# Two expert FFNs around an attention: one pass of norms and choices for all tokens, then gather, first and second products by quarters of the expert sets, with weights fetched into unused parts of the large tile

## What was changed

Both FFNs are rearranged. The first stage only norms, turns, scores and chooses; the copies of all 16 blocks stay in `xlb` (32 KB of each partition instead of 8). The choices are turned to token order in `ptok` by ScalarE. Then come, for each of the four expert sets, a gather (32 tiles, each of four matmuls of 128 columns against a block-wise one-hot `bd`), the first products and the second products, in an order that alternates sets. Each set has a quarter of X of its own; while a quarter is not yet in use, it takes the weights of other sets. The weights are fetched by set, many of them during the first stage. The gather and the second products share four PSUM banks, emptied in turn by ACT and DVE. For f = 1 the projection weights go into X as soon as the last head's first products are through, and the projection has two pairs of banks. The selection masks of sets 0 and 1 are made inside the second products of set 3, those of sets 2 and 3 behind it. The weights of head 0 come in four half transfers, at blocks 8 to 11 of the combining stage, instead of two whole ones at block 7.

```diff
+REGION = [3, 1, 2, 0]
+AT_DISPATCH = [0, 1, 3, 6]
+AT_SECOND = [2, 4, 5, 7]
...
...
         xa = sb(t1, "xa", [128, 4096], F32)
         t1.close()
-        f2s = sb(p1, "f2s", [128, 8192], BF16)
+        f1x = sb(p1, "f1x", [128, 8192], BF16)
         xlnT = sb(t1, "xlnT", [128, 4096], F32)
         t1.close()
+        inner = sb(t1, "inner", [128, 4096], BF16)
+        f2x = sb(t1, "f2x", [128, 4096], BF16)
...
-        r1.close()
-        inner = sb(r1, "inner", [128, 8192], BF16, side="right")
-        xlb = sb(r1, "xlb", [128, 4096], BF16, side="right")
-        f1s = sb(r1, "f1s", [128, 4096], BF16, side="right")
+        xlb = sb(r1, "xlb", [128, 16384], BF16, side="right")
...
-        def f1_slot(k):
-            t = f1s if k % 4 < 2 else xlb
-            return t[:, 2048 * (k % 2): 2048 * (k % 2 + 1)]
-        def f2_slot(i):
-            return f2s[:, 4096 * (i % 2): 4096 * (i % 2 + 1)]
-        X5 = X[:].rearrange("p (i c e g) -> p i c e g", i=4, c=8, e=128)
+        def f1_at(s):
+            return [X[:, 16384: 24576], X[:, 40960: 49152], f1x[:], f1x[:]][s]
+        def f2_at(s, dh):
+            if s == 3:
+                return xlb[:, 0: 4096] if dh else f2x[:]
+            o = [32768, 0, 8192][s] + 4096 * dh
+            return X[:, o: o + 4096]
+        wp_sb = X[:, 0: 8192]
+        def gathered(s):
+            return X[:, 16384 * REGION[s]: 16384 * (REGION[s] + 1)]
         def expert_out(s, n, dh):
...
+            return gathered(s)[:, 1024 * n + 512 * dh: 1024 * n + 512 * (dh + 1)]
+        def at_w(f, pos, r):
+            return 256 * f + 32 * pos + r
+        def w_evacuated(w):
+            return (v_w if w % 2 else a_w), w // 2 + 1
...
+            def load_f1(s):
+                e.dma_start(f1_at(s).rearrange("p (k n) -> p k n", k=4),
+                            f1[4 * s: 4 * (s + 1)].rearrange("k p n -> p k n")
+                            ).then_inc(s_f1[s], 16)
+            def load_f2(s, dh):
+                e.dma_start(f2_at(s, dh).rearrange("p (b d) -> p b d", b=8),
...
+            if f == 1:
+                e.wait_ge(p_m, 16 * H)
+                e.dma_start(wp_sb.rearrange("p (c d) -> p c d", c=8),
+                            wp.rearrange("(c p) d -> p c d", p=128)).then_inc(s_wp, 16)
+            load_f1(0)
+            if f == 1:
+                e.wait_ge(p_s, SCORES[NSTEP])
             norm(0)
             for n in range(16):
-                m = 16 * f + n
...
+                e.wait_ge(g_ap, 16 * f + n + 1)
+                e.tensor_copy(xlb[:, 1024 * n: 1024 * (n + 1)],
                               slot(xa_use(f, 0, n))).then_inc(g_ca, 1)
+                if n in (1, 3):
+                    load_f2(0, n // 2)
+                if n == 6:
+                    load_f1(1)
+                if n == 10:
+                    if f == 1:
+                        e.wait_ge(p_av, NSTEP)
+                        e.wait_ge(p_sa, H)
+                        e.wait_ge(v_nat, 16 * H)
+                    load_f2(1 if f == 0 else 2, 0)
+                    load_f2(1 if f == 0 else 2, 1)
+            e.wait_ge(p_lg, 4 * (f + 1))
+            e.memset(inner[:], 0.0).then_inc(g_z, 1)
             if f == 1:
                 e.wait_ge(p_pj, 16)
-                e.memset(inner[:], 0.0).then_inc(g_z, 1)
+            load_f2(2 if f == 0 else 1, 0)
+            load_f2(2 if f == 0 else 1, 1)
             e.wait_ge(p_t, 32 * (f + 1))
             e.wait_ge(g_ca, 16 * (f + 1))
-            load_f2(0)
-            e.wait_ge(p_di, 128 * (f + 1))
-            for k in range(2, 8):
-                load_f1(k)
-            load_f2(1)
-            for s in range(1, 4):
-                if s < 3:
-                    for k in range(4 * s + 4, 4 * s + 8):
-                        load_f1(k)
-                load_f2(2 * s)
-                load_f2(2 * s + 1)
+            load_f1(2)
+            load_f2(3, 0)
+            e.wait_ge(p_f1, 16 * f + 12)
+            load_f1(3)
+            e.wait_ge(p_w, at_w(f, AT_DISPATCH[3], 32))
+            load_f2(3, 1)
...
-                if f == 0 and n == 7:
-                    head_weights(e, 0)
+                if f == 0 and 8 <= n < 12:
+                    first_weights(e, n - 8)
+        def first_weights(e, i):
+            e.wait_ge(p_cb, 16)
+            to, of, c = [(wq_sb, wqT, 0), (wk_sb, wkT, 0), (wq_sb, wqT, 4), (wk_sb, wkT, 4)][i]
+            e.dma_start(to[:, 1024 * c: 1024 * (c + 4)].rearrange("p (c i) -> p c i", c=4),
+                        of[0].rearrange("(c p) i -> p c i", p=128)[:, c: c + 4, :]
...
-            def project(n, cs=range(8)):
-                if n > 0 and cs[0] == 0:
-                    e.wait_ge(v_pa, n)
-                for c in cs:
+            def project(n):
+                if n > 1:
+                    e.wait_ge(v_pa, n - 1)
+                for c in range(8):
...
...
-                        e.wait_ge(*di_evacuated(f, r - len(banks)))
-                    e.matmul(pbank(banks[r % len(banks)]),
-                             xlb[:, 1024 * (n % 4) + 128 * c: 1024 * (n % 4) + 128 * (c + 1)],
-                             bd[:, 512 * (n % 2): 512 * (n % 2 + 1)],
-                             start=True, stop=True).then_inc(p_di, 1)
+            def dispatch(s):
+                for t in range(4):
+                    e.wait_ge(v_bd, 16 * f + 4 * s + t + 1)
+                    if s == 0:
+                        e.wait_ge(g_ca, 16 * f + 4 * t + 4)
+                    for c in range(8):
+                        w = at_w(f, AT_DISPATCH[s], 8 * t + c)
+                        if w >= 4:
+                            e.wait_ge(*w_evacuated(w - 4))
+                        for b in range(4):
+                            n = 4 * t + b
+                            i = e.matmul(bank(w % 4, 128, 128 * b),
...
+                                         bd[:, 512 * t + 128 * b: 512 * t + 128 * (b + 1)],
+                                         start=True, stop=True)
+                        i.then_inc(p_w, 1)
             if f == 1:
-                project(0)
-                project(1)
-                project(2)
-            for n in range(20):
-                if n < 16:
-                    tokens(n)
-                if f == 1 and n < 4:
+                for n in range(3):
+                    project(n)
+            for n in range(16):
+                tokens(n)
+                if f == 1 and n + 3 < 16:
                     project(n + 3)
...
                     logits(n // 4)
...
             def first(s):
+                e.wait_ge(a_w, at_w(f, AT_DISPATCH[s], 32) // 2)
+                e.wait_ge(v_w, at_w(f, AT_DISPATCH[s], 32) // 2)
+                e.wait_ge(s_f1[s], 16 * (f + 1))
                 for k in range(4 * s, 4 * s + 4):
-                    e.wait_ge(s_f1[k % 4], 16 * (4 * f + k // 4 + 1))
                     if k >= 2:
                         e.wait_ge(a_in, 16 * f + k - 1)
                         e.wait_ge(v_in, 16 * f + k - 1)
                     for h in range(2):
-                        es = 8 * k + 4 * h
+                        es = 8 * (k % 4) + 4 * h
                         for c in range(8):
-                            i = e.matmul(bank(4 + k % 2, 256, 256 * h),
-                                         f1_slot(k)[:, 256 * c + 128 * h: 256 * c + 128 * (h + 1)],
-                                         X5[:, :, c, es: es + 4, :],
+                            o = 2048 * (k % 4) + 256 * c + 128 * h
+                            i = e.matmul(bank(4 + k % 2, 256, 256 * h), f1_at(s)[:, o: o + 128],
+                                         gathered(s)[:, 2048 * c + 64 * es: 2048 * c + 64 * es + 256],
                                          start=(c == 0), stop=(c == 7))
                     i.then_inc(p_f1, 1)
...
-                             start=True, stop=True).then_inc(p_sel, 1)
+            def select(s, t):
+                m = [2 * t + s, 8 + 2 * t + s - 2][s // 2]
...
-                    i2 = 2 * s + dh
-                    e.wait_ge(s_f2[i2 % 2], 16 * (4 * f + i2 // 2 + 1))
+                    e.wait_ge(s_f2[2 * s + dh], 16 * (f + 1))
                     for n in range(16):
-                        r = 32 * s + 16 * dh + n
-                        if r >= 4:
-                            e.wait_ge(*f2_evacuated(f, r - 4))
+                        w = at_w(f, AT_SECOND[s], 16 * dh + n)
+                        e.wait_ge(*w_evacuated(w - 4))
...
-                                                 512 * (r % 4): 512 * (r % 4 + 1)],
-                                             inner[:, o: o + 32],
-                                             f2_slot(i2)[:, b: b + 512],
+                                                 512 * (w % 4): 512 * (w % 4 + 1)],
+                                             inner[:, b + 32 * n: b + 32 * n + 32],
+                                             f2_at(s, dh)[:, b: b + 512],
...
+                        i.then_inc(p_w, 1)
```

(201 more changed lines are left out.)

135 lines of the change are left out of this document (43 added, 92 removed).

## What the kernel has to compute

```python
def ffn(x, controller, f1, bias, f2):            # t = 32 tokens of a group, 64 groups in a sequence
    grouped = x.reshape(B, g, 32, d)
    logits = einsum('bgtd,des->bgtes', grouped, controller) + tie     # e = 32 experts, s = 4 sets
    perm = (logits == max(logits, axis=-3, keepdims=True))            # one token for each expert and set
    dispatched = einsum('bgtd,bgtes->bgesd', grouped, perm)
    inner = relu(einsum('bgesd,desf->bgesf', dispatched, f1) + bias)  # f = 32
    intermediate = einsum('bgesf,esfd->bgesd', inner, f2)
    return einsum('bgesd,bgtes->bgtd', intermediate, perm)

x = x + 0.5 * ffn(layernorm(x), ...)
x = x + attention(layernorm(x), ...)             # 16 heads with full-width keys and queries, causal
x = x + 0.5 * ffn(layernorm(x), ...)
```

## Baseline

| | |
|---|---|
| timed, median of 3 | 3685.9 us |
| the 3 times | 3433.33, 3728.17, 3685.9 us |
| the profiled execution's own time | 3418.5 us |
| its span (slowest core) | 3417.0 us |
| spans of the 8 cores | 3391.8 to 3417.0 us |
| granted clock, mean of each core | 0.965 to 0.969 |
| PE busy | 3076.2 us, 90% |
| DVE, ACT, POOL busy | 45%, 38%, 11% |
| first TensorE instruction of head 0's products (L824) in the chain | at 428 us |

### Profiler output for the unedited kernel

How to read it: one execution, slowest core, us unless ns; L and a number is a source line. 1 busy time by engine, 2 the same in 40 slices (tenths; PEclk the granted TensorE clock), 3 DMA queues, 4 the chain that set the end, 5 groups by cost and what they waited for, 6 DMA issues and landing times.

```text
span 3417.0 us, 57761 instructions; the slowest of 8 cores (3391.8 to 3417.0 us)
## 1 busy us (share of the span) xinstructions
PE 3076.2 (90%) x20688; PEld 1605.9 (47%) x20688; DVE 1524.8 (45%) x3693; ACT 1300.0 (38%) x2305; POOL 360.2 (11%) x495
## 2 busy tenths in 40 slices
PE   4786299999999999999999999999999999978777
PEld 2353145455545554555445454545454555443353
DVE  4566145353535352535353534444353535245455
ACT  2554224242433334333434343434242424333442
POOL 3213210101010100000010101010101010002211
PEclk9798599999999999999999999999999999989899
DMA  3295672707061606252433426150707060023297
GB/s 97 54 139 150 148 108 38 111 8 108 8 105 17 99 14 99 35 81 37 76 59 57 65 47 91 25 94 19 114 4 109 11 105 14 25 56 105 68 149 222
DMA packets 125572, 253.79 MB, mean 74 GB/s; under 512 B 16880, under 2 KB 35952, under 8 KB 125296
## 3 DMA queue, kind: packets, MB, share of 16 engines
q0 software_dynamic: 109968, 205.55, 37.2%
q1 hardware_dynamic: 15328, 44.54, 4.0%
HBM read 396.85 MB, written 25.17 MB: 124 GB/s over the span
## 4 chain that ended last, share of the span: by engine, by line
PE 82%; DMA 6%; DVE 4%; issue 4%; ACT 3%; POOL 1%; SPq 0%; DVEq 0%; ACTq 0%; POOLq 0%
PE psF L871 26%; PE psF L844 26%; PE psF L824 13%; PE psT L794 4%; PE psF L690 3%; DMA xa<-x 2%; PE psO L779 2%; PE psF L855 2%; PE psO L604 2%; ACT PT_sb L1252 2%; PE psF L628 1%; PE psF L659 1%; PE psF L577 1%; DMA xlb<-f 1%; DMA xa<-xs 1%
## 5 line engine op out<-in xcount | busy, mean ns | idle before, releaser
L871 PE MATMUL psF<-ln_fm,Q_sb 128*128 128x512 bf16 (+3 forms) x5120 | 1004.0, 347 | 19.8 <-ACT P_sb L1293 18.7
L844 PE MATMUL psF<-ln_fm,M_sb 128*128 128x512 bf16 x4096 | 886.7, 379 | 0.0
L871 PEld LDWEIGHTS psF<-ln_fm,Q_sb 128*128 128x128 bf16 x5120 | 464.6, 98 | 433.6 <-issue 36.9
L1275 ACT ACTIVATE Q_sb<-psF,u_sb 128x512 bf16<-128x512 f32 x512 | 351.9, 687 | 754.6 <-PE psF L844 514.8
L844 PEld LDWEIGHTS psF<-ln_fm,M_sb 128*128 128x128 bf16 x4096 | 400.5, 98 | 481.6
L1135 DVE TENSOR_REDUCE mxv<-psF 128x1 f32<-128x512 f32 (+2 forms) x234 | 237.6, 1030 | 651.3 <-PE psF L871 650.9
L1293 ACT ACTIVATE P_sb<-psF,nmx 128x1024 bf16<-128x1024 f32 (+7 forms) x384 | 330.2, 863 | 366.6 <-DVE nmx L1150 311.9
L824 PE MATMUL psF<-wk_sb,wq_sb 128*128 128x512 bf16 x2048 | 452.0, 380 | 0.5 <-DVE c_sb L1092 0.5
L1252 ACT ACTIVATE PT_sb<-psT 128x1024 bf16<-128x1024 bf16 (+7 forms) x384 | 297.4, 774 | 363.5 <-PE psT L794 363.5
L524 POOL DMA_DIRECT2D nat<-wkqv x256 | 136.0, 541 | 2006.1 <-DVE nat L1058 2003.9
L824 PEld LDWEIGHTS psF<-wk_sb,wq_sb 128*128 128x128 bf16 x2048 | 197.0, 98 | 232.5 <-issue 2.8
(11 more groups left out here) (89 smaller groups left out, 2069.9 us busy)
## 6 DMA issues: line engine op xcount, KB each, us to landing
nat<-wkqv POOLq DMA_DIRECT2D x256, 256.0 KB, 7.7
wq_sb<-wqT POOLq DMA_DIRECT2D x16, 2048.0 KB, 20.1
wk_sb<-wkT POOLq DMA_DIRECT2D x16, 2048.0 KB, 32.0
f2s<-f POOLq DMA_DIRECT2D x16, 1024.0 KB, 9.8
xs<-xa SPq DMA_DIRECT2D x32, 512.0 KB, 3.5
xa<-x SPq DMA_DIRECT2D x16, 512.0 KB, 3.6
f1s<-f POOLq DMA_DIRECT2D x16, 512.0 KB, 12.8
xlb<-f POOLq DMA_DIRECT2D x16, 512.0 KB, 12.0
```

Source lines behind the costliest of these rows:

```text
L844: i = e.matmul(bank(b), M_sb[:, 1024 * c + 128 * jb: 1024 * c + 128 * (jb + 1)], ln2_fm[:, 2048 * c + 512 * ts: 2048 * c + 512 * (ts + 1)] ...
L871: i = e.matmul(bank(b, kw), Q_sb[:, 2048 * c + 128 * qb: 2048 * c + 128 * (qb + 1)], ln2_fm[:, 2048 * c + 512 * i2: 2048 * c + 512 * i2 + kw],
L1275: e.activation(Q_sb[:, 2048 * jb + 512 * ts: 2048 * jb + 512 * (ts + 1)], bank((FIRST["Q", h] + n) % 6), AF.Identity, bias=u_sb[:, 8 * (h ...
```

## Timing with the edit

Change in run time: -1.3%.

The changed kernel takes 3384.55 us (median of four, 3381.34 to 3389.25). Its ratio to the kernel before is 0.9868, interval 0.9843 to 0.9892; timed once more beside the last experiments it is 0.9897, interval 0.9863 to 0.9930. So it is 1.0 to 1.3% faster, where 2.4% was forecast. The forecast of 3597 us was scaled from a median of 3685.9 us, so it has to be read as the ratio 0.976.

What follows compares the result with a forecast made beforehand. It took the gathers and second products to be bound by copies, not TensorE; 16 us (first FFN), 8 (head 0's weights) and 57 (second FFN) made 81, 3418 to about 3337, scaled to 3597 us, range 3320 to 3650.

Steps and rivals of the forecast that it cites:

- The time is 3597 us: Whole kernel: the profiled 3418 us becomes about 3337, 2.4% less; scaled on the median, 3685.9 x 0.976 = 3597 us.
- The four gathers, the products and the handovers take 153 us, bound by the copies: Behind the first stage: 4 x 13 us of gathers, 61.5 second products, 34 first products, 6 handovers; combining begins near 263.
- the 6 for handovers: Between gathers and products behind the first stage: 6 us for handovers, within the 153 us sum.
- the 61.5 us: Second products of all sets: bound by the same copies as the gathers, 44.3 + 17.2 = 61.5 us.
- Without the gathers, the first stage of the first FFN ends at 110 us instead of 162: First FFN: the stage keeps turning, logits (32.0 us of TensorE) and norm-chain waits; its end is estimated at 110 us.
- Early weights end the wait for f1: First products: they waited 11.2 us for f1 in the first FFN; in the second FFN the f1 wait goes.
- Splitting head 0's weights gives 8 us: First combining stage: the split breaks up the 34.7 us wait for x; the bytes remain, so 8 us.
- The second FFN gains 57 us net: Second FFN: first stage ends near 3150 instead of 3247; gathers return as 52 us, the f1 wait goes; net 57 us.
- The gathers' term: First stage of the second FFN: it loses 54 us of gather matmuls.
- The wait for the weights: First stage of the second FFN: the 10.5 us wait for the projection weights is lost.
- the single banks: First stage of the second FFN: most of the 14.8 us for single banks is lost.
- Strongest way to end slower: First stage: weight transfers delay fetches of x, and two times 52 us of serial gathers follow: 3710 us; slower by over 2%: 0.10.

Runs made afterwards that it cites:

- the last experiments: Two runs on the changed kernel: projection and head-weight edits both undone, ratio 0.9960; choices behind the statistics plus early weights behind the first stage, ratio 0.9842.
- the first profile: First of two profiled executions of the changed kernel, which was later timed and profiled once more unchanged; own time 3389.3 us.

## Review

### Why the prediction had the direction right and the size wrong

The main cause of the measured outcome: the rearrangement takes the gathers out of the first stage of each FFN, but most of the time comes back behind the stage, where the gathers now run by themselves, bound by their copies. All times here are medians over the eight cores. In the first FFN the stage is over 31.4 us sooner and the part from there to combining takes 32.8 us more (150.3 instead of 117.5); in the second the stage is 56.1 us shorter and the part behind it takes 40.0 us more (153.9 instead of 113.9). The whole change is 1.0 to 1.3% faster, 29 us of the profiled span. The rest of the gain comes from transfers that were moved: splitting head 0's weights into four transfers gives 9 us (with the four issued together, combining to head 0 took 144.2 instead of 134.8 us), and fetching the projection's weights earlier gives 7 us (2627.1 instead of 2620.2 us with the late fetch). With these and the second pair of banks undone the kernel has the ratio 0.9960 (0.9943 to 0.9977) to the kernel before, against 0.9897 with them: by the times the moved parts carry somewhat more than half of the gain, by the profiled spans 12 of 29 us.

The forecast had 81 us: 16 from the first FFN, 8 from head 0's weights, 57 from the second FFN. The prediction, step by step:

- *The time is 3597 us.* The base was wrong: it was scaled from a median of 3685.9 us, while the kernel before takes 3417 to 3433 us. The 2.4% on that would have been 3335 to 3350 us; measured were 3384.6.
- *The four gathers, the products and the handovers take 153 us, bound by the copies.* Right: 150.3 us from the first gather to combining in the first FFN (128.3 to 278.6), and 154 in the second. The 64 copies of VectorE in the gathers took 0.687 us each, with 1.5 us idle before all of them. The parts were off by less than 5 us each: the gathers took 48 us instead of 52, the first products 32 instead of 34, the second products with the masks 69 instead of 61.5 and the 6 for handovers. In the 61.5 us the copies were not the only bound, though: 17.2 of them are VectorE waiting for TensorE's second products.
- *Without the gathers, the first stage of the first FFN ends at 110 us instead of 162.* This is the step that failed first. It ended at 128.3 us, so combining began at 278.6 us, as before (277.2), and the 16 us forecast there were not won. The 110 us were an estimate with only the logits' 32 us taken from a row. Two causes were shown. The weights of the experts now share the DMA engines with the first blocks of x: the first fetch of x took 16.3 to 17.6 us over the eight cores, before 4.9 to 6.3, and the first logits started at 42.2 instead of 32.5 us. With the weights issued behind the stage the fetch took 5.5 to 7.1 us, and the last logits started 12.7 us sooner. And VectorE waits for the logits before it makes the statistics of a later block, so that norm, turn and the slot of x wait as well; with the choices put behind the statistics the last logits started 6.3 us sooner. With both, they started 21.3 us sooner, the gathers at 107.0 us and combining at 263.5. The page "DMA: Bandwidth & Descriptors" of the Trainium skill says in its section "Rules for kernel authors" that spreading transfers over the issuing engines brings no bandwidth, as all run on the same 16 DMA engines and interleave; the trace agrees, as x is issued by SyncE and the weights by GpSimd, and the fetch of x on the slowest core fell from 17.6 to 6.1 us when the weights were away.
- *Early weights end the wait for f1.* The wait of 11 us did go, but not because the fetch was early: with all weights issued behind the first stage the first products still started 12.7 us behind the first gather, against 13.0. The first gather alone is long enough to cover the fetch. What the early fetches did save is 5.6 us later, in the second products of set 0 (15.9 instead of 21.5 us).
- *Splitting head 0's weights gives 8 us.* Right; 9.4 us with the other changes in place.
- *The second FFN gains 57 us net.* This is the largest miss, 39 of the 52 us by which the sum was too high: measured were 16.0 us up to combining and 7.0 us by the earlier start of the projection, less 4.7 us in the last combining. The step that failed is again the end of the first stage. The forecast let it end 97 us sooner, though its own terms (54 us of gathers, 10.5 of waiting for weights, most of 14.8 for single banks) give at most 79; measured were 63 (56.1 and 7.0). The gathers' term was right: with the other parts undone the stage was 54.5 us shorter. The wait for the weights was worth 7 us and not 10.5, and the single banks between 1 and 6 us and not most of 14.8. What comes back was right too: the gathers and products took 40 us more than before, against a forecast of 52 less the wait for f1.
- *Strongest way to end slower: weight transfers hold up x, and two times 52 us of gathers come on top, 3710 us.* The holding up was real and cost 12.7 us at the last logits, 9 us of span, too little to turn the sign. The 3710 us do not follow from the terms: two times 52 us on 3685.9 are 3790.

One pause was in no forecast. The selection masks of sets 2 and 3 are made behind the last second products. Between the last of these and combining 7 us pass on TensorE in each of the two FFNs, in which it runs ten short matmuls for the masks and waits for VectorE; before, 1.1 us passed. In the second, on the slowest cores, TensorE and then VectorE of the changed kernel, and TensorE of the kernel before (start, duration, what):

```profile
3320.20 1.91 PE L708 MATMUL psF<-xlb,inner 128*32 128x512 bf16 x32
...
3329.20 11.04 PE L755 MATMUL psF<-X,sel 128*128 128x512 bf16 x40
```

```profile
3321.79 1.28 DVE L1091 CAST X<-psF 128x512 bf16<-128x512 f32 x2
3322.99 7.25 DVE L1024 TENSOR_TENSOR sel<-psO,pmask 128x512 bf16<-128x512 f32 x10
3331.19 0.69 DVE L1067 SCALAR_TENSOR_TENSOR xa<-psF,xa 128x512 f32<-128x512 f32 x1 [0.95 <-PE psF L755]
```

```profile
3354.68 8.03 PE L690 MATMUL psF<-f2s,inner 128*32 128x512 bf16 x144
3363.77 8.58 PE L725 MATMUL psF<-X,sel 128*128 128x512 bf16 x39 [1.06 <-DVE X L1004]
```

L708 and L690 are second products, L755 and L725 the combining. This pause lies ahead of combining, so the 16.0 us are net of it. It does not explain the 4.7 us lost in the last combining. Those appear at its end: VectorE's last add ends 6.3 us behind TensorE's last matmul, before 1.5 us. Why is open.

### What to carry to other kernels

Work taken out of a stage shortens it only by what it added to the stage's own chain: follow that chain without the work before writing down an end time, fetch, statistics, norm, turn, and whatever an engine waits for in between. In a loop that looks ahead, put the operation that waits for the slowest producer behind the look-ahead work, not ahead of it; here that alone lowered the span by 15 us. Then ask where the work goes: here the two stages became 31 and 56 us shorter, and 33 and 40 us came back behind them. And an early fetch into free memory is no gain where something else already covers it, while it can delay the first data that the stage needs; here it saved 6 us and cost 13.

### What the runs showed of the hardware that I had not expected

The logits of the first stage got slower as the stage got emptier. The same 16 matmuls took 8.98 and 6.97 us for the second and third group before, and 10.19 and 8.68 us in the changed kernel, on the slowest cores; the medians over the cores are 7.7 and 7.1 us before, 9.8 and 9.9 us after. The stretches from 60 to 80 us (length, busy time and count of PE, PEld, DVE, ACT, POOL, then the granted clock, the busy share of the DMA engines and GB/s), first of the kernel before, then of the changed one:

```profile
60.00:80.00 20.00, 14.68 (x44) 7.01 (x44) 6.94 (x15) 7.42 (x16) 4.02 (x4) 0.83 0.18 59
```

```profile
60.00:80.00 20.00, 14.16 (x37) 8.19 (x38) 4.47 (x14) 5.14 (x14) 8.43 (x9) 0.66 0.60 139
```

The granted clock there was 0.66 instead of 0.83, a mean over the two levels of 1.2 and 2.4 GHz; over the eight cores it was 0.60 to 0.70 instead of 0.83 to 0.91. Even with both causes removed, the first three logits took 9.6 to 9.9 us and the clock was 0.66 from 40 to 60 us. TensorE ran 37 matmuls in the stretch instead of 44, so some of what the gathers' removal saved was paid back in clock. That the missing gathers are the reason is argued from these rows; no run puts other work in their place.

The same shows at the last combining. Behind the 7 us of masks TensorE was granted 0.81 to 0.93 in the first 12 us of combining, over the eight cores of the first profile; before, 1.1 us behind the last second product, it was granted 1.00 on all eight. That the pauses among the masks are the reason is argued, too.
